# Thin attention with value products in 32-column tiles, and zeros and ones that stay in their buffers

### What does this kernel compute?

```python
def _L0_attn_ref(x, Wq, bq, Wk, bk, Wv, bv, Wo, bo):       # heads of 8, causal
    q, k, v = heads(x @ Wq + bq), heads(x @ Wk + bk), heads(x @ Wv + bv)
    scores = jnp.einsum('bhqd,bhkd->bhqk', q, k) * scale + bias[None]
    attn = jax.nn.softmax(jnp.where(causal, scores, -jnp.inf), axis=-1)
    out = jnp.einsum('bhqk,bhkd->bhqd', attn, v)
    return out.transpose(0, 2, 1, 3).reshape(B, T, C) @ Wo + bo

def _L0_xattn_ref(iQ, iK, iV, mask, Wq, Wk, Wv, Wo, sn_bias):   # 77 keys of the context
    scores = jnp.where(mask[:, None, :, :], NEG, q @ k.T / sqrt(D))
    t = jax.nn.relu(scores + sn_bias)
    t = t * t
    attn = t / (t.sum(-1, keepdims=True) + IEPS)
    return merged(attn @ v) @ Wo.T

x = x + _L0_attn_ref(_layernorm(x, axis=-1), ...)
x = x + _L0_xattn_ref(_layernorm(x, axis=-1), ctx_1024, ctx_1024, mask_BxSxS2_bk1, ...)
...
```

### Which lines change?

Zeros and ones of `v` and `q_heads` are written before the first sublayer, and again only where a wide sublayer has overwritten them, there after the norm or in a feed-forward block. Value operands of a thin head are 32 columns; four heads' products go to four 32-column tiles of TensorE and land on four strips of one PSUM bank. Twelve probability buffers replace four. The bank is copied by ScalarE as it is, and matmuls with 0/1 matrices bring sums and values to matching rows for the division. The maxima go into row 0 of a strip, one row copied per head, in turn by ScalarE and VectorE; before they were added to 32 rows by VectorE. The relu mask is added to the scores by a bf16 matmul. Idle matmuls before scores become fewer, wide sublayers get their ones in `k_high` from GpSimd, and the order of steps of thin attentions is planned anew. The diff, cut:

```diff
-MAX_ROW, BY_KEY, BY_QUERY, MASKED = 24, 25, 27, 29
+MAX_ROW, BY_KEY, BY_QUERY, MASKED = 0, 25, 27, 29
...
+QUADED = [8 * g + 4 * b + i for i in range(4) for g in range(2) for b in range(2)]
...
+def moves():
+
+    p = Pack()
+    strip, half = np.arange(128) // 32 * 32, np.arange(128) % 16
+    for name, source in (("sums", strip + 16 + half), ("values", strip + half)):
+        for g in range(2):
+            m = np.zeros((128, 128), np.float32)
+            to = np.arange(128)[np.arange(128) % 32 // 16 == g]
+            m[source[to], to] = 1
+            p.add(f"{name}_{g}", m)
+    return p
+
+
...
-WARM_NORM, WARM_NORM_AGAIN, WARM_FEATURES, WARM_SCORE, WARM_END, WARM_OUT = 8, 8, 2, 2, 8, 3
+WARM_NORM, WARM_NORM_AGAIN, WARM_FEATURES, WARM_SCORE, WARM_END, WARM_OUT = 8, 8, 2, 1, 8, 3
...
+    def heads_blank(self, e, c, wide):
+
+        at = 4 * c * wide
+        return e.memset(self.q_heads[:, at:at + 4 * wide].bitcast(F32), 0.0)
+
+    def value_sums(self, e, slots):
+
+        for t in slots:
+            for g in range(2):
+                last = e.memset(self.thin_heads(t, g, 16), 1.0)
+        return last
+
+    def thin_heads(self, t, g, offset, rows=128):
+
+        at = (CTX_V if t == 4 else t * THIN_V) + g * 256 + offset
+        v = self.v[0:rows, at:at + 2 * 136].rearrange("p (b r) -> p b r", r=136)[:, :, 0:128]
+        return v.rearrange("p b (i c) -> p b i c", c=32)[:, :, :, 0:8]
+
+    def move(self, name):
...
-            self.units = [tuple(range(h, h + 4)) for h in range(0, heads, 4)] if relu else \
-                [(0,), (1,)] + [(h, h + 1) for h in range(2, heads, 2)]
+            self.units = [(h, h + 1) for h in range(0, heads, 2)]
...
+    def plan_quads(self):
+
+        tiles, pairs = self.step_tiles, len(self.units)
+        skew = len(tiles) // 2
+        slots = []
+        for at in range(pairs // 2 * len(tiles) + skew):
+            slot = []
+            for odd in range(2):
+                q, i = divmod(at - odd * skew, len(tiles))
+                if 0 <= q < pairs // 2:
+                    slot += [(p, tiles[i]) for p in self.units[2 * q + odd]]
+            slots.append(slot)
+
+        scores = [] if self.relu else [(p, t) for p in range(self.heads) for t in self.score_steps]
+        per_unit = 2 * len(self.score_steps)
+        total = self.heads * len(tiles)
+        lead = per_unit * 3 // 2 if skew else per_unit * 3
+        late = [(4 * c - 4 if self.relu else (4 * c - (2, 1)[side == "k"]) * per_unit // 2, (kind, side, c))
+                for kind, side, c in self.late]
+
+        ev, done, guards, count, waiting = [], 0, 0, 0, []
+
+        def score(upto):
+            nonlocal done, guards
+            while done < min(upto, len(scores)):
+                project(done)
+                ev.append(("score",) + scores[done])
+                if count == 0:
+                    ev.append(("warm",))
+                done += 1
+                if done > (guards + 1) * per_unit or done == len(scores):
+                    guard()
+
+        def project(at):
+            while late and late[0][0] <= at:
+                ev.append(late.pop(0)[1])
+
+        def guard():
+            nonlocal guards
+            if not self.relu and guards < pairs and (guards + 1) * per_unit <= done:
+                ev.append(("guard", guards))
+                guards += 1
+
+        score(per_unit)
+        if self.value_scale:
+            ev.append(("ka", "out"))
+        score(lead)
+        for slot in slots:
+            for i, (p, t) in enumerate(slot):
+                while not self.relu and guards <= self.unit_of[p]:
+                    score(done + 1)
+                    guard()
+                ev.append(("expo", p, t))
+                if self.relu:
+                    project(count)
+                count += 1
+                score(lead + min(per_unit // 2, count // 2) + count * len(scores) // total)
+                if i == 1:
+                    while waiting:
+                        ev.append(waiting.pop(0))
+            for q in {p // 4 for p, t in slot if p % 4 == 3}:
+                t = [t for p, t in slot if p == 4 * q + 3][0]
+                waiting.append(("value", q, t))
+                if t == tiles[-1] and q % 2:
+                    waiting.append(("lift", q // 2))
+        assert not late and guards == (0 if self.relu else pairs) and done == len(scores)
+        ev += waiting
+        for i in range(self.tiles):
+            ev += [("move", i), ("divide", 0, i)]
+        return ev
...
+    def probs(self, n):
+
+        co = self.sub.core
+        if self.wide or n % 12 < 4:
+            return co.p[:, n % (4 if self.wide else 12), :]
+        at = MORE_P + (n % 12 - 4) * N
+        return co.v[:, at:at + N]
+
+    def probs_free(self, e, n):
+
+        if self.wide and n >= 4:
+            e.wait_ge(self.sub.s["valued"], n - 3)
+        elif not self.wide and n >= 12:
+            e.wait_ge(self.sub.s["valued"], self.used[self.order[n - 12]])
 
...
-    def fill(self, e):
+    def fill(self, e, normed):
 
         co, s = self.sub.core, self.sub.s
-        tiles = len(self.key_tiles)
-        if not self.wide:
-            e.memset(co.q_heads[:, 0:4 * N].bitcast(F32), 0.0).then_inc(s["padded"], 1)
-        if self.wide:
-
-            v = co.v[:, 0:tiles * self.vw].rearrange("p (h two c) -> p h two c", two=2, c=128)
+        if not self.ones and not self.blank:
+            return
+
+        e.wait_ge(s["normed"], normed)
+        for c in self.blank:
+            co.heads_blank(e, c, self.nq).then_inc(s["padded"], 1)
+        if self.ones:
+            v = co.v[:, 0:self.ones].rearrange("p (h two c) -> p h two c", two=2, c=128)
             e.memset(v[:, :, 0, 64:128], 1.0).then_inc(s["filled"], 1)
-            e.wait_ge(s["filled"], 1)
             e.memset(v[:, :, 1, 0:64], 1.0).then_inc(s["filled"], 1)
-            return
-        if self.relu:
-            e.memset(co.spare[:, 0:N], 0.0)
-        e.memset(co.v[:, 0:tiles * self.vw + 128], 0.0).then_inc(s["filled"], 1)
-        e.wait_ge(s["filled"], 1)
-        for t in range(tiles):
-            for g in range(2):
-                at = t * self.vw + g * 1024
-                ones = co.v[:, at:at + 8 * 136].rearrange("p (h r) -> p h r", r=136)
-                ones = ones[:, :, 64:72] if g == 0 else ones[:, :, 0:8]
-                last = e.memset(ones, 1.0)
-        last.then_inc(s["filled"], 1)
-        for c in range(1, 4):
-            e.memset(co.q_heads[:, 4 * c * N:(4 * c + 4) * N].bitcast(F32), 0.0).then_inc(s["padded"], 1)
+
+            e.wait_ge(s["filled"], 2)
+            e.memset(co.k_high[64:65, :].bitcast(F32), 1.0).then_inc(s["filled"], 1)
+
+    def blank_wait(self, e, c):
+
+        if c in self.blank:
+            e.wait_ge(self.sub.s["padded"], self.blank.index(c) + 1)
 
     def project_tensor(self, e):
...
+    def guard_row(self, pos):
+
+        co, r, qc = self.sub.core, STRIP * (pos % 4) + MAX_ROW, self.q_col(pos)
+        return co.q_heads[r:r + 1, qc:qc + self.nq], co.ps[r:r + 1, TURN_BANK, 0:self.nq]
...
+    def value_quad(self, e, step):
+
+        co, s = self.sub.core, self.sub.s
+        _, q, tiles, _ = step
+        numbers = [self.order.index((pos, tiles)) for pos in range(4 * q, 4 * q + 4)]
+        opens = tiles == self.step_tiles[0] and q % 2 == 0
+        closes = tiles == self.step_tiles[-1] and q % 2 == 1
+        e.wait_ge(s["probs"], max(numbers) + 1)
+        for t, place in zip(tiles, self.places(tiles)):
+            first, m, _ = self.expo_queries(t)
+            for i, n in enumerate(numbers):
+                last = e.matmul(co.ps[STRIP * i:STRIP * i + STRIP, VALUE_BANK + q // 2, first:first + m],
+                                co.v[:, self.v_cols(4 * q + i, t)], self.probs(n)[:, place],
+                                start=opens and t == tiles[0], stop=closes and t == tiles[-1],
+                                skip_group_check=True)
+        last.then_inc(s["valued"], 1)
+
+    def move_tensor(self, e, i):
+
+        co, s = self.sub.core, self.sub.s
+        e.wait_ge(s["lifted"], 2 if i == 0 else 3)
+        if i == 0:
+            e.wait_ge(co.moves_loaded, 16)
+        for name, out in zip(("sums", "values"), self.moved(i)):
+            for g in range(2):
+                at = (2 + g) * N + i * 128
+                last = e.matmul(out, co.move(f"{name}_{g}"), co.o[:, at:at + 128], start=g == 0, stop=g == 1,
+                                skip_group_check=True)
+            if i == 0 or name == "values":
+                last.then_inc(s["moved"], 1)
+
+    def moved(self, i):
+
+        ps = self.sub.core.ps
+        return ps[:, MOVE_BANKS[i], 0:128], ps[:, MOVE_BANKS[i] if i else TURN_BANK, 128:256]
+
     def attend_vector(self, e, link):
 
...
+            elif kind == "guard" and not self.wide:
+                u = step[1]
+
+                e.wait_ge(s["guard_turned"], u + 1)
```

(91 more changed lines are left out.)

157 lines of the change are left out of this document (81 added, 76 removed).

### Where does the old version spend its time?

How to read it: one execution, slowest core, us unless ns; L and a number is a source line. 1 busy time by engine, 2 the same in 40 slices (tenths; PEclk the granted TensorE clock), 3 DMA queues, 4 the chain that set the end, 5 groups by cost and what they waited for, 6 DMA issues and landing times. The chain is left out here.

```text
span 1198.7 us, 13471 instructions; the slowest of 8 cores (1186.6 to 1198.7 us)
## 1 busy us (share of the span) xinstructions
PE 1021.9 (85%) x4617; PEld 623.1 (52%) x4651; DVE 713.1 (59%) x1445; ACT 510.3 (43%) x1008; POOL 91.0 (8%) x84
## 2 busy tenths in 40 slices
PE   1899978858999889989985899759978998889888
PEld 0466533634555344545651466427934555577557
DVE  4555477576663557677636755476466754486454
ACT  1234343324344547665520334322456654575342
POOL 4100020040000100000004000220000001000300
PEclk9799979777999999999997899979999998899799
DMA  3000010010000000000000000100000003000400
GB/s 108 1 1 1 11 64 27 1 71 1 1 0 1 21 1 0 1 1 1 1 28 27 1 1 1 47 0 1 1 8 0 1 1 101 1 2 1 149 1 5
DMA packets 3356, 20.61 MB, mean 17 GB/s; under 512 B 653, under 2 KB 1114, under 8 KB 2522
## 3 DMA queue, kind: packets, MB, share of 16 engines
q1 hardware_dynamic: 3290, 19.75, 5.0%
HBM read 19.62 MB, written 0.13 MB: 16 GB/s over the span
## 5 line engine op out<-in xcount | busy, mean ns | idle before, releaser
L1412 PE MATMUL ps<-p,v 128*128 128x512 f32 (+6 forms) x944 | 363.4, 481 | 2.7 <-DVE p L1476 2.7
L1537 ACT ACTIVATE p<-ps 128x512 f32<-128x512 f32 (+6 forms) x392 | 197.9, 508 | 333.7 <-PE ps L1396 158.4
L501 PE MATMUL ps<-idle,identity_b 128*128 128x512 bf16 x569 | 169.1, 410 | 16.1 <-PEq L1614 9.2
L1412 PEld LDWEIGHTS ps<-p,v 128*128 128x128 f32 x944 | 161.5, 195 | 37.5 <-DVE p L1476 9.4
L1450 DVE TENSOR_REDUCE guard_thin<-ps 128x1 f32<-128x512 f32 (+4 forms) x256 | 122.3, 496 | 90.9 <-PE ps L1350 62.7
L1393 PE MATMUL ps<-q_heads,k_parts 128*128 128x512 f32 (+4 forms) x288 | 151.8, 541 | 7.7 <-DVE q_heads L1464 6.4
L1486 DVE RECIPROCAL sums<-sums 128x128 f32<-128x128 f32 x86 | 81.6, 948 | 71.2 <-ACT sums L1515 70.5
L1388 PE MATMUL ps<-q_high,k_both 128*128 128x512 f32 (+4 forms) x184 | 109.4, 595 | 2.2 <-DVE q_low L1459 2.1
L1347 PE MATMUL ps<-k_parts,q_heads 128*128 128x512 f32 (+4 forms) x256 | 105.0, 425 | 0.9 <-DVE guard_thin L1450 0.5
L1450 DVE TENSOR_REDUCE guard_wide<-ps 128x1 f32<-128x512 f32 (+1 forms) x128 | 82.4, 656 | 19.6 <-PE ps L1347 12.7
L501 PEld LDWEIGHTS ps<-idle,identity_b 128*128 128x128 bf16 x603 | 54.0, 104 | 70.1 <-issue 42.0
(11 more groups left out here) (321 smaller groups left out, 1519.2 us busy)
## 6 DMA issues: line engine op xcount, KB each, us to landing
v<-in_L_ffn_gate_up SPq DMA_DIRECT2D x1, 2816.0 KB, 16.4
weights_odd<-in_L_ffn SPq DMA_DIRECT2D x1, 2135.0 KB, 9.7
weights_odd<-in_L_attn SPq DMA_DIRECT2D x1, 2113.0 KB, 10.1
weights_odd<-in_L_xattn SPq DMA_DIRECT2D x1, 2050.0 KB, 9.4
weights_odd<-in_L_ffn SPq DMA_DIRECT2D x1, 1540.0 KB, 8.2
weights_odd<-in_L_xattn SPq DMA_DIRECT2D x1, 1359.0 KB, 7.0
weights_even<-in_L_xattn SPq DMA_DIRECT2D x1, 832.5 KB, 5.6
weights_odd<-in_L_attn_g SPq DMA_DIRECT2D x1, 816.5 KB, 5.3
```

Of the source, the lines that this page charges most:

```text
L501: e.matmul(self.ps[:, bank, :], self.identity_b[:, :], self.idle[:, :], start=True, stop=True, skip_group_check=True)
L1412: last = e.matmul(ps[:, VALUE_BANK + g % 2, first:first + m], co.v[0:keys, self.v_cols(pos, t)], co.p[0:keys, n % 4, place], start=opens a ...
L1537: e.activation(co.p[0:keys, n % 4, 0:m], bank, ACT.Exp, scale=self.scale).then_inc(s["probs"], 1)
```

### What were the times without the change?

| | |
|---|---|
| device time, median of 2 runs | 1216.8 us (1208.3 to 1225.31) |
| the profiled execution: time, span | 1200.48 us, 1198.7 us |
| PE busy, in the span | 1021.9 us (85%), 4617 instructions |
| PE weight loads | 623.1 us (52%) |
| VectorE busy | 713.1 us (59%) |
| ScalarE busy | 510.3 us (43%) |
| GpSimd busy | 91.0 us (8%) |
| value products, line 1412, all sublayers | 363.4 us, 944 records |
| idle matmuls, line 501 | 169.1 us, 569 records |

### What happened to the run time?

The kernel now needs 6.5% less time.

The changed kernel takes 1128.8 us (1123.3 to 1144.3, 11 runs) against 1203.5 us before in the same sessions. The ratio is 0.9354 with a 95% interval of 0.9327 to 0.9382: faster by 6.5%, where 1048 us was forecast.

A forecast was written before the change was run, and what follows sets the result against it. TensorE was taken to bound the thin attentions before, VectorE after. From 1217 us, attentions took off 114, norm fills 35, fewer idle matmuls 15, clock 10, and ends added 6: 1049; predicted 1048 us, range 990 to 1115.

The forecast's parts named there:

- TensorE bounds the thin attentions, and four narrow value products take the time of one: Sublayers with 8-wide heads: TensorE sets the pace; four 32-column products side by side take about one 128-column product's time.
- VectorE becomes the limit, with slack at 3.7 us a head in the full attention and 2.9 in the causal ones: Full and two causal attentions: PE falls to 2.8 and 2.2 us a head, VectorE limits; 32 and 24 each saved.
- The small attentions and fewer idle matmuls: Local, relu and last attentions save 12, 16 and 6 us; fewer idle matmuls in the ramp give 15 us.
- A clock that recovers sooner: PE's granted clock recovers sooner after the change, saving 10 us.
- The norms: Normalising multiply takes 1.66 us against 0.29 for a plain product while GpSimd fills buffers; moving the fills saves 35 us.
- The ends: End of each sublayer: moves through PE before the division and a coarser end cost about 6 us.

### Why was the prediction wrong?

The forecast was 1048 us (its sum gives 1049) with a range of 990 to 1115, and the kernel took 1128.8 us. The forecast also counted down from 1217 us, the median of two runs of the kernel before, where ten runs have 1203.5: it forecast a saving of 169 us, and 75 came.

- **"TensorE bounds the thin attentions, and four narrow value products take the time of one": right.** PE was full in them before. A group of four products of 512 columns takes 1.06 us, where one wide product of two records took 1.02. With the four made 128 columns wide again, all else as changed, a group took 4.15 us and the kernel 1212.0 us. The Trainium skill, "TensorEngine Tiling (Array Packing)", section Overview, states up to four times for a dimension of 32 or less; the trace agrees, with 4 x 1.02 to 1.06, or 3.8 times.
- **"VectorE becomes the limit, with slack at 3.7 us a head in the full attention and 2.9 in the causal ones", worth 80 us in these three: wrong, and this is the step that failed.** No engine was full. In 20 us of the full attention (core 6) PE was busy for 14.8 us, VectorE for 9.8 and ScalarE for 10.8, and from the first score to the last value product the three took 281 us in sum where they had taken 296 (mean of cores): 15 us shorter, not 80. The new order collects four heads' probabilities before their products, and 12 buffers are too few for it: the exponential of step n waits for a group of products that is queued on PE behind the next scores, and PE then waits for the exponential. **The cause of the missing gain is this ring of 12 buffers: with 16 and nothing else changed the kernel took 1055.3 us instead of 1128.8 (67 us less by the ratios to the kernel before), and PE's waits for exponentials went from 32.8 us to about 3.** With them the time at the lower clock fell too. It acts only where 14 steps are begun before a group is issued: those three sublayers fell from 116, 130 and 130 us to 94, 113 and 106, the others stayed.
- **The same step with the ring mended: near the forecast in size, wrong in its mechanism.** With 16 buffers the three attentions proper are 75 us shorter than before, of 80 forecast. But PE is busy 93 to 94% of that time and VectorE 57 to 63%, so VectorE is not what holds them. The step had PE at 2.8 us a head in the full attention and 2.2 in the causal ones, 2.9 and 2.2 us less than before; over the whole phase PE's busy time fell by 2.2 and 1.6 us a head, to 4.9 and 4.0. That the sum comes out near is luck: PE's saving was taken too large, and the limit put on VectorE took about as much off again.
- **The small attentions and fewer idle matmuls: too large.** 34 us were forecast for the local, the relu and the last attention, and 21 came (mean of cores); the 15 us for fewer idle matmuls no run tested by itself. All attentions proper, forecast 129 us shorter with the idle matmuls, came out 36 shorter with 12 buffers and 96 with 16.
- **A clock that recovers sooner, 10 us: wrong in its sign.** Mean time at the lower of the two levels (1.2 against 2.4 GHz) rose from 156 to 190 us a core. PE had been full in the causal attentions before and had gaps behind most groups after, and in them the clock fell. On the cores of the changed kernel the sublayer with the global causal attention took 124 us with 27 us at the lower level, 132 with 55, and 135 with 65: about 0.3 us for each. Three idle matmuls behind each group brought 1105.0 us. This cost is a follower of the ring: with 16 buffers the low time is 125 us.
- **The norms, 35 us: right mechanism, sized too small.** They gave 60 us on core 1, from 100 to 41 us over nine attentions. The forecast took only the multiplies' own busy time. It left out that a step on 128x4 elements was held too (6.06 us), and that PE and the clock stood behind them. With one fill of 5.2 us and short ones beside four norms again, the kernel with 16 buffers went from 1055.3 us to 1086.4 (25 us more by the ratios); with fills in pieces of 1.8 us the changed kernel went only from 1128.8 to 1137.8 (15 by the ratios). The Trainium skill, "GPSIMD Engine Reference", section Specifications, says that GpSimd shares its SBUF interfaces with VectorE, with contention for instructions in a 2-port mode or with two SBUF inputs. The trace agrees that tensor_scalar and a fill are in each other's way; in which mode the tensor_scalar ran no run here shows. A tensor_tensor with two SBUF inputs of 128x4 took 0.16 us in the middle of a fill, as it does alone; for this pair, a small tensor_tensor and a fill, which reads nothing, the measurement decides.
- **The ends, 6 us lost: too small.** They cost 21 us on core 1, from 45 to 65 us over six sublayers. Sixteen move products (3.84 us at full clock) stand in PE's order ahead of 8 idle matmuls (1.89 us), and the first output product waits behind both. Without those 8, the kernel with 16 buffers went from 1055.3 to 1045.2 us, and the ends became 10 us shorter.

The gain of 75 us thus is a sum of faster norms and of the overlap of value products, less the longer ends. What the attentions lost to the ring is larger than any other term of the miss: with 16 buffers the time is 7 us from the forecast, but the saving, 148 us, is still 21 us short of the 169 forecast; and that the time is so near is in part luck, as it rests on a count from 1217 us, on norms that brought more and on ends that cost more than was said.

### What carries over to other kernels?

When products are collected into groups, count how many results are begun from the first member of a group to the moment the group is issued (14 here), and give the ring at least that many. By the plan 14 would do; 16 was what was run. A ring that is short (12) couples two engines at most groups, and the busy share of the page does not show it (PE 85% before, 86% after). After a large cut of one engine's work, look at which waits alternate between engines, not at which engine is next in busy time. Put large GpSimd fills where VectorE does no tensor_scalar on SBUF, or cut them into short pieces, and put idle matmuls ahead of what PE waits for, not behind new work.

### What did the runs show of the hardware?

- A float32 VectorE tensor_scalar from SBUF to SBUF that meets a GpSimd fill ends when that fill ends or 0.1 us later, whatever its own size: 6.06 us for 128x4 elements against a fill of 7.05 us, 4.31 us against one of 5.2 us, 0.17 us alone. Tensor_tensor of 128x4 (0.16 us), reciprocal (0.18 us) and batch statistics (0.28 us) beside the same fills took what they take alone.
- Four float32 products of 32 columns each, on four strips of one PSUM bank, take 1.06 us at full clock and 1.94 us at the lower level, for 512 columns; each has its own moving operand of 128 rows.
- In the first sublayer the granted clock was 0.97 and 0.86 in two stretches of 20 us in which PE had a gap behind most groups, and 1.00 in the same stretches when three idle matmuls filled it or when 16 buffers removed it. The cores of one run differed by up to 21 us of span (1098.1 to 1119.7 us) and spent 157 to 227 us at the lower level; over the eight of them each us there goes with 0.3 us more span.
